# Roots by ScalarE's square root and VectorE's reciprocal in the last batch of a graph-attention kernel, batch 14 normalised by GpSimd, and a shorter flag

## The chip, the cores and the metric

One NeuronCore of a Trainium2 chip. The metric is device time in microseconds (us), the median over several executions.

## The reference

There are 16 batches of 512 rows with 128 features (`x`, float32) and a 512x512 int32 matrix `adj` of zeros and ones for each batch. For one batch, cut to what matters:

```python
e_struct = einsum('bid,bjd,rd->bijr', x, x, a_rel)          # 5 relation types
e_time   = einsum('bijt,rt->bijr', cos(adj[..., None] * time_w), t_rel)
e        = leaky_relu(e_struct + e_time, 0.2)
sel      = e at relation clip(adj - 1, 0, 4)
alpha    = softmax(where((adj >= 1) & (adj <= 5), sel, -9e15), axis=-1)
y        = x + einsum('bij,bjd->bid', alpha, x)
out      = (y - mean(y)) / sqrt(var(y) + 1e-5)              # over the 128 features
```

The kernel computes this by a fast way for an `adj` of zeros and ones, and keeps a general way (five relation types, any row) behind a flag. The flag is set when a row's extreme score or its sum of exponentials lies where the fast way may not be used. With the inputs of this case the flag is zero, and the general way is branched over.

## The kernel before, in words

A batch is four tiles of 128 rows. For each tile TensorE makes 128x512 scores (three passes over split operands), ScalarE and VectorE add the `adj` term, take the row extreme and the leaky slope, ScalarE takes the exponential with its row sum, TensorE transposes the 128x512 weights (L500), ScalarE copies them out of PSUM (`copy_pT`, L658), and TensorE multiplies them with `x` (`weigh`, L513: for each tile four float32 products of 128 columns, each of which shows as two passes in the trace). VectorE scales by the inverse sum and adds `x` (`residual`, L902; in the last batch `last_y`, L925), and takes the row's statistics (`bn_stats` L909 and L930, `bn_aggr` L917 and L937). GpSimd then adds epsilon, takes the negative mean (`variance`, L390 and L391), raises to the power -0.5 (`root`, L396) and applies both to the four tiles (`normal`, L402). SyncE stores the batch (`store`, L298).

The order on each engine is written out by hand; every wait is on a semaphore, and each engine's instructions are issued in the order of the program. The batches are staged over each other: while batch b is weighed, batch b+1 is scored. Each semaphore wait stands in front of the instruction that needs it, and what follows it on that engine waits too.

The end differs. GpSimd takes the root of batch 14 (L396) and one product more, `late_shift` (L428, the negative mean times the root). `late_normal` on ScalarE (L669) then applies scale and shift to the four tiles, and SyncE stores the batch in one piece of 256 KB (L327). The last batch, 15, goes tile by tile on VectorE: `last_y`, `last_stats`, `last_moments`, then `last_variance` (L942, adds epsilon), then `last_root` on GpSimd (L408, the power) for tiles 0 and 1 together, tile 2 and tile 3. Tiles 0 and 1 are normalised by ScalarE (L738, with `last_first_shift`, L948) and stored from ScalarE's queue (L741). Tiles 2 and 3 are normalised by VectorE (`last_normal`, L954) and stored from SyncE's queue (L330).

The flag is made beside it: `off_a` and `off_b` (L1043, L1045, L1049) are built from the row extremes before the last batch's statistics. `off_c` is built from the row sums and `off_a` by two instructions (L1071, L1073). Then a maximum of `off_b` and `off_c` (L1076), a maximum along the row to one column (L1078), a product with a column of ones on TensorE that adds the 128 partitions into one number (L575), and a conversion to an integer (`off_int`, L1080). All five engines load that integer into a register (SyncE L337, TensorE L577), and branch on it (SyncE L338, TensorE L578). SyncE then waits for all eight store semaphores (L334), and the kernel ends when the engines have drained and met.

ScalarE's functions come from tables. The kernel loads the table for the sine at L673 and the one for the exponential at L677, each time with an otherwise unused activation of one column that makes the load come early.

Of the kernel before, what the change touches and what calls it, by code (L numbers as in the profile page):

```python
# [5 lines left out]
def gnn_resnorm_kernel(  # L6
# [55 lines left out]
    with ctx:  # L62
# [60 lines left out]
        late_shift = sb("late_shift", [P, NT], f32)  # L123
# [9 lines left out]
        off_row = sb("off_row", [P, 1], f32)  # L133
# [87 lines left out]
        last_var_ready = sem("last_var_ready")  # L221
        rstd_ready = sem("rstd_ready")
        y_ready = sem("y_ready")
        late_y_ready = sem("late_y_ready")
        shift_ready = sem("shift_ready")
        last_stats_ready = sem("last_stats_ready")
        last_moments_ready = sem("last_moments_ready")
        first_shift_ready = sem("first_shift_ready")
# [40 lines left out]
        def _(sp):  # L269
# [56 lines left out]
            sp.wait_ge(late_y_ready, NT)  # L326
            sp.dma_start(out_v[LAST - 1], y_sb[k][:]).then_inc(stored[k], 16)  # L327
# [4 lines left out]
            def all_stored():  # L332
                for k in range(YBUF):
                    sp.wait_ge(stored[k], 16 * (B // YBUF) + (16 if k == LAST % YBUF else 0))  # L334
# [15 lines left out]
        def _(pool):  # L350
# [54 lines left out]
            def last_root(lo, hi):  # L405
                k = LAST % 2
                pool.wait_ge(last_var_ready, hi - 1)
                nc.gpsimd.tensor_tensor(rstd[k][:, lo:hi], var_eps[k][:, lo:hi], half_neg[:, lo:hi],  # L408
                                        ALU.pow).then_inc(rstd_ready, 1)

# [16 lines left out]
            k = (LAST - 1) % 2  # L427
            nc.gpsimd.tensor_tensor(late_shift[:], neg_mean[k][:], rstd[k][:], ALU.mult).then_inc(shift_ready, 1)  # L428
            last_root(0, 2)
            last_root(2, 3)  # L430
            last_root(3, 4)
# [16 lines left out]
        def _(pe):  # L448
# [126 lines left out]
            nc.tensor.matmul(xT_ps[0:1, 0, 0:1], off_row[:], ones_col[:], start=True, stop=True).then_inc(off_sum, 1)  # L575
# [30 lines left out]
        def _(act):  # L606
# [58 lines left out]
            def late_normal(b):  # L665
                k, ky = b % 2, b % YBUF
                act.wait_ge(shift_ready, 1)
                for t in range(NT):
                    nc.scalar.activation(y_sb[ky][:, t, :], y_sb[ky][:, t, :], ACT.Identity, bias=late_shift[:, t:t + 1],  # L669
                                         scale=rstd[k][:, t:t + 1]).then_inc(late_y_ready, 1)  # L670

            act.wait_ge(ones_ready, 2)
# [61 lines left out]
            late_normal(LAST - 1)  # L734
            k, ky = LAST % 2, LAST % YBUF
            act.wait_ge(first_shift_ready, 1)
            for t in range(2):
                nc.scalar.activation(y_sb[ky][:, t, :], y_sb[ky][:, t, :], ACT.Identity, bias=first_shift[:, t:t + 1],  # L738
                                     scale=rstd[k][:, t:t + 1]).then_inc(first_rows_ready, 1)
# [24 lines left out]
        def _(dve):  # L764
# [174 lines left out]
            def last_variance(lo, hi):  # L939
                k = LAST % 2  # L940
                dve.wait_ge(last_moments_ready, hi)
                nc.vector.tensor_scalar(var_eps[k][:, lo:hi], mean_var[k][:, lo:hi, 1], EPS, None,  # L942
                                        ALU.add).then_inc(last_var_ready, 1)

            def last_first_shift():
                k = LAST % 2
                dve.wait_ge(rstd_ready, LAST + 1)
# [3 lines left out]
            def last_normal(t, roots):  # L951
                k, ky = LAST % 2, LAST % YBUF
                dve.wait_ge(rstd_ready, LAST + roots)
# [192 lines left out]
```

## Time and profile before

| What | us |
|---|---|
| Median of 3 runs (lowest, highest) | 144.45 (144.42, 144.85) |
| Time of the profiled execution | 144.49 |
| Its span, from the first to the last instruction | 142.5 |
| TensorE matmul busy | 136.6 (96%) |
| TensorE weight load busy | 123.8 (87%) |
| VectorE busy | 132.8 (93%) |
| ScalarE busy | 131.6 (92%) |
| GpSimd busy | 92.6 (65%) |
| In 136 to 142.5 alone: TensorE, VectorE, ScalarE, GpSimd busy | 1.56, 3.98, 2.48, 2.60 |

The span is what the trace shows; 1.99 us of the execution's time lie outside it. Start times in the rows are from the span's start. The engines are PE (TensorE matmul), PEld (its weight load), DVE (VectorE), ACT (ScalarE), POOL (GpSimd) and SP (SyncE); a name with a q is the sequencer or queue of that engine. The last row of the table says that in the last 6.5 us no engine is busy for much more than half of the time: there the order of waits counts, not the load.

### The profile page before, as it was taken

The numbers are of one execution on the slowest core, as the hardware profiler recorded it, in microseconds if no ns is written. First come the engines' busy times: TensorE is split into PE (matmuls) and PEld (weight loads), VectorE is DVE, ScalarE is ACT, GpSimd is POOL, SyncE is SP. The second block draws the span as 40 slices with busy tenths as digits, with TensorE's granted clock in tenths as the row PEclk, the third lists the DMA queues.
The fourth block names the chain that finished last, engine by engine and source line by source line (L and its number), as shares of the span: only waits on it lengthen the run. The fifth ranks groups of instructions, "written<-read, shape, count | busy, mean of one in ns | idle before, by whom it ended". The sixth has DMA issues, their size and how long they took to land.

```text
span 142.5 us, 3453 instructions
## 1 busy us (share of the span) xinstructions
PE 136.6 (96%) x987; PEld 123.8 (87%) x987; DVE 132.8 (93%) x456; ACT 131.6 (92%) x285; POOL 92.6 (65%) x157
## 2 busy tenths in 40 slices
PE   7999999999999999999999999999999999999950
PEld 7648989989999999999999999999999998999940
DVE  4799999999999999999999999999999989989983
ACT  4799999999999999999999999999999999899851
POOL 2131507736969595986959596895959598751871
PEclk9999999999999999999999999999999999999997
DMA  2999967999989999999999899989684202211025
GB/s 79 317 318 192 328 81 247 224 300 178 348 134 311 207 325 204 327 168 308 191 328 169 287 222 271 237 282 365 207 231 170 74 0 78 74 46 30 5 74 147
DMA packets 52928, 28.80 MB, mean 202 GB/s; under 512 B 28329, under 2 KB 44718, under 8 KB 52910
## 3 DMA queue, kind: packets, MB, share of 16 engines
q1 hardware_dynamic: 52608, 28.45, 75.1%
q8 instruction: 8, 0.13, 0.4%
q10 hardware_dynamic: 302, 0.14, 0.4%
q14 instruction: 10, 0.08, 0.2%
HBM read 24.38 MB, written 4.19 MB: 201 GB/s over the span
## 4 chain that ended last, share of the span: by engine, by line
PE 92%; DVE 4%; DMA 1%; issue 1%; ACT 1%; POOL 0%; DVEq 0%
PE o_ps L513 38%; PE pT_ps L500 19%; PE ring L489 10%; PE ring L490 10%; PE ring L491 10%; PE ring L485 1%; PE ring L513 1%; DMA w_rows<-in_L_gnn_time_w_dram 1%; DVE y_sb L925 1%; PE xT_ps L466 1%; PE o_ps L485 1%; DVE mean_var L937 0%; PE ring L480 0%; DVE theta L782 0%; DVE stats L930 0%
## 5 line engine op out<-in xcount | busy, mean ns | idle before, releaser
L513 PE MATMUL o_ps<-x_sb,pT_sb 128*128 128x128 f32 x480 | 58.8, 275 | 0.0
L513 PEld LDWEIGHTS o_ps<-x_sb,pT_sb 128*128 128x128 f32 x480 | 57.2, 192 | 1.4 <-ACT pT_sb L658 0.2
L650 ACT ACTIVATE p_sb<-e_sb,low_all 128x512 f32<-128x512 f32 x64 | 46.9, 739 | 0.0
L872 DVE CUSTOM_DVE_ANT_0 e_sb<-ring,near_sb 128x512 f32<-128x512 f32 x63 | 42.6, 679 | 1.4
L861 DVE SCALAR_TENSOR_TENSOR near_sb<-adj_sb,ring 128x512 f32<-128x512 int32 x57 | 38.7, 678 | 2.7 <-issue 1.0
L658 ACT COPY pT_sb<-pT_ps 128x512 f32<-128x512 f32 x62 | 37.1, 603 | 2.4 <-PE pT_ps L500 2.1
L643 ACT ACTIVATE ring<-ring,c_lift 128x512 f32<-128x512 f32 x57 | 37.7, 677 | 1.0 <-DVE near_sb L861 0.5
L500 PE MATMUL pT_ps<-ident,p_sb 128*128 128x128 f32 x248 | 36.9, 273 | 0.0
L500 PEld LDWEIGHTS pT_ps<-ident,p_sb 128*128 128x128 f32 x248 | 29.9, 142 | 4.9 <-ACT p_sb L650 0.8
L373 POOL TENSOR_TENSOR halves<-xT_rooted,halves 128x512 fp32r<-128x512 f32 x13 | 16.6, 1277 | 24.3 <-ACT halves L631 24.3
L489 PE MATMUL ring<-halves 128*128 128x512 f32 x60 | 27.5, 458 | 0.0
L402 POOL TENSOR_SCALAR y_sb<-y_sb,neg_mean,rstd 128x128 f32<-128x128 f32 x56 | 24.4, 451 | 1.6
L491 PE MATMUL ring<-halves 128*128 128x512 f32 x60 | 23.6, 393 | 0.0
L490 PE MATMUL ring<-halves 128*128 128x512 f32 x60 | 23.5, 392 | 0.0
L384 POOL TENSOR_SCALAR halves<-halves,a_sign 128x1024 fp32r<-128x1024 f32 x15 | 17.5, 1169 | 7.4 <-DVE halves L880 7.2
L902 DVE SCALAR_TENSOR_TENSOR y_sb<-o_ps,inv_sum,x_sb 128x128 f32<-128x128 f32 x60 | 18.7, 335 | 0.2 <-DVE inv_sum L892 0.2
L909 DVE BATCH_NORM_STATS2 stats<-y_sb 128x6 f32<-128x128 f32 x60 | 16.9, 286 | 0.0
L396 POOL TENSOR_TENSOR rstd<-var_eps,half_neg 128x4 f32<-128x4 f32 x15 | 15.6, 1041 | 0.3
L491 PEld LDWEIGHTS ring<-halves 128*128 128x128 f32 x60 | 11.2, 187 | 2.6
L650 ACT ACTIVATION_READ_ACCUMULATOR p_sb<-e_sb,low_all 128x1 f32 x64 | 13.5, 211 | 0.0
L489 PEld LDWEIGHTS ring<-halves 128*128 128x128 f32 x60 | 11.4, 189 | 0.8 <-POOL halves L384 0.3
L490 PEld LDWEIGHTS ring<-halves 128*128 128x128 f32 x60 | 11.5, 191 | 0.6
(109 smaller groups left out, 111.8 us busy)
## 6 DMA issues: line engine op xcount, KB each, us to landing
adj_sb<-in_adj_dram SPq DMA_DIRECT2D x15, 1024.0 KB, 6.5
x_sb<-in_x_dram SPq DMA_DIRECT2D x15, 256.0 KB, 6.6
out_dram<-y_sb SPq DMA_DIRECT2D x15, 256.0 KB, 5.1
x_blk<-in_x_dram SPq DMA_DIRECT2D x52, 64.0 KB, 5.4
adj_sb<-in_adj_dram SPq DMA_DIRECT2D x4, 256.0 KB, 4.0
x_sb<-in_x_dram SPq DMA_DIRECT2D x2, 128.0 KB, 2.3
out_dram<-y_sb ACTq DMA_DIRECT2D x1, 128.0 KB, 1.9
out_dram<-y_sb SPq DMA_DIRECT2D x1, 128.0 KB, 1.9
```

Of the source, the lines that this page charges most:

```text
L402: nc.gpsimd.tensor_scalar(y_sb[ky][:, t, :], y_sb[ky][:, t, :], neg_mean[k][:, t:t + 1], rstd[k][:, t:t + 1], ALU.add, ALU.mult).then_inc( ...
L489: nc.tensor.matmul(to, rest, hv[:, 2, :], start=True, stop=False)
L490: nc.tensor.matmul(to, high, hv[:, 3, :], start=False, stop=False)
L491: nc.tensor.matmul(to, high, hv[:, 2, :], start=False, stop=True).then_inc(score_done, 1)
L500: last = nc.tensor.transpose(pT_bank(b, t)[:, c, :], p_sb[b % 2][:, t, c, :], ident[:])
L513: last = nc.tensor.matmul(to, pT_sb[b % 2][:, c, t, :], x_sb[b % XBUF][:, c, :], start=(c == 0), stop=(c == NT - 1))
L643: nc.scalar.activation(to, score_bank(b, t), ACT.Relu, bias=c_lift[:], scale=LIFT).then_inc(lift_ready, 1)
L650: nc.scalar.activation(p_sb[k][:, t, :, :].rearrange("p c q -> p (c q)"), e_sb[k][:, t, :], ACT.Exp, bias=low_all[:, at:at + 1], scale=-1. ...
L658: nc.scalar.copy(pT_sb[b % 2][:, :, t, :], pT_bank(b, t)[:]).then_inc(pT_ready, 1)
L861: nc.vector.scalar_tensor_tensor(near, adj_sb[b % ADJBUF][:, t, :], -1.0, term, ALU.add, ALU.add).then_inc(adj_added, 1)
L872: nc.vector.tensor_tensor_reduce(out=e_sb[k][:, t, :], in0=score_bank(b, t), in1=near_sb[at % NEARBUF][:], scale=-SLOPE * BIG, scalar=3.0e ...
L902: nc.vector.scalar_tensor_tensor(y_sb[ky][:, t, :], o_ps[k][:, t, :], inv_sum[k][:, t:t + 1], x_sb[b % XBUF][:, t, :], ALU.mult, ALU.add). ...
```

## The change

Batch 14 is normalised by GpSimd's `normal` as all batches before it, and stored in two pieces of 128 KB, each when its two tiles are done. For batch 15 ScalarE takes the square root of variance plus epsilon (`deviation`, three instructions, after a new table load that an activation of one column calls), VectorE takes the reciprocal (`last_inverse`, three instructions), and the additions of epsilon and GpSimd's powers go. The order of `last_first_shift`, the moments and `last_y` on VectorE changes. `off_c` is built by one instruction, the maximum of `off_b` and `off_c` and that along the row go. Two products with the column of ones, over 64 columns each, add `off_b` and `off_c` over the partitions into one row of 64 numbers in PSUM, and one maximum over this row gives `off_int`. One memset is added at the start (`eps_col`), for which ScalarE's first activation waits as well.

```diff
@@ SyncE, the end
             k = (LAST - 1) % YBUF
-            sp.wait_ge(late_y_ready, NT)
-            sp.dma_start(out_v[LAST - 1], y_sb[k][:]).then_inc(stored[k], 16)
+            for lo in (0, 2):
+                sp.wait_ge(y_ready, NT * (LAST - 1) + lo + 2)
+                sp.dma_start(out_v[LAST - 1][:, lo:lo + 2], y_sb[k][:, lo:lo + 2]).then_inc(stored[k], 16)
@@ SyncE, all_stored: the semaphore of batch 14's buffer too is awaited at one more DMA
-                    sp.wait_ge(stored[k], 16 * (B // YBUF) + (16 if k == LAST % YBUF else 0))
+                    sp.wait_ge(stored[k], 16 * (B // YBUF) + (16 if k in ((LAST - 1) % YBUF, LAST % YBUF) else 0))
@@ GpSimd, the end
             variance(LAST - 1)
             root(LAST - 1)
-            k = (LAST - 1) % 2
-            nc.gpsimd.tensor_tensor(late_shift[:], neg_mean[k][:], rstd[k][:], ALU.mult).then_inc(shift_ready, 1)
-            last_root(0, 2)
-            last_root(2, 3)
-            last_root(3, 4)
+            normal(LAST - 1)
@@ TensorE, the end
             pe.wait_ge(off_ready, 1)
-            nc.tensor.matmul(xT_ps[0:1, 0, 0:1], off_row[:], ones_col[:], start=True, stop=True).then_inc(off_sum, 1)
+            pe.wait_ge(off_step, 3)
+            to = xT_ps[0:1, 0, 0:B * NT]
+            nc.tensor.matmul(to, ones_col[:], off_b[:], start=True, stop=False)
+            nc.tensor.matmul(to, ones_col[:], off_c[:], start=False, stop=True).then_inc(off_sum, 1)
@@ ScalarE
-            def late_normal(b): ...
+            def deviation(lo, hi):
+                act.wait_ge(last_moments_ready, hi)
+                nc.scalar.activation(spread[:, lo:hi], mean_var[LAST % 2][:, lo:hi, 1], ACT.Sqrt,
+                                     bias=eps_col[:]).then_inc(spread_ready, 1)
+
+            def first_normal(t):
+                k, ky = LAST % 2, LAST % YBUF
+                act.wait_ge(first_shift_ready, 1)
+                nc.scalar.activation(y_sb[ky][:, t, :], y_sb[ky][:, t, :], ACT.Identity, bias=first_shift[:, t:t + 1],
+                                     scale=rstd[k][:, t:t + 1]).then_inc(first_rows_ready, 1)
-            act.wait_ge(ones_ready, 2)
+            act.wait_ge(ones_ready, 3)
@@ ScalarE, the end
             for t in range(NT):
                 copy_pT(LAST, t)
-            late_normal(LAST - 1)
-            ...
-            for t in range(2):
-                nc.scalar.activation(y_sb[ky][:, t, :], ..., ACT.Identity, bias=first_shift[:, t:t + 1], ...)
+            nc.scalar.activation(table[:, 0:1], ones_col[:], ACT.Sqrt).then_inc(table_ready, 1)
+            deviation(0, 2)
+            first_normal(0)
+            deviation(2, 3)
+            first_normal(1)
+            deviation(3, 4)
             act.wait_ge(first_rows_ready, 2)
             act.dma_start(out_v[LAST][:, 0:2], y_sb[ky][:, 0:2]).then_inc(stored[ky], 16)
@@ VectorE
-            def last_variance(lo, hi): ...
+            def last_inverse(lo, hi, spreads):
+                k = LAST % 2
+                dve.wait_ge(spread_ready, spreads)
+                if lo == 0:
+                    dve.wait_ge(y_ready, NT * (LAST - 1))
+                nc.vector.reciprocal(rstd[k][:, lo:hi], spread[:, lo:hi]).then_inc(last_inverse_ready, 1)
+            nc.vector.memset(eps_col[:], EPS).then_inc(ones_ready, 1)
@@ VectorE, the end
             last_y(0)
             last_stats(0)
+            last_moments(0)
             last_y(1)
             last_stats(1)
-            last_moments(0)
             last_moments(1)
-            last_variance(0, 2)
             last_y(2)
+            last_inverse(0, 2, 1)
+            last_first_shift()
             last_stats(2)
+            last_y(3)
             last_moments(2)
-            last_variance(2, 3)
-            last_y(3)
             last_stats(3)
-            last_first_shift()
             last_moments(3)
-            last_variance(3, 4)
-            last_normal(2, 2)
-            nc.vector.tensor_scalar(off_c[:], sum_all[:], N - 0.5, None, ALU.is_lt).then_inc(off_step, 1)
-            nc.vector.tensor_tensor(off_c[:], off_c[:], off_a[:], ALU.is_gt).then_inc(off_step, 1)
-            last_normal(3, 3)
-            nc.vector.tensor_tensor(off_a[:], off_b[:], off_c[:], ALU.max).then_inc(off_step, 1)
-            nc.vector.reduce_max(off_row[:], off_a[:], axis=AX.X).then_inc(off_ready, 1)
+            last_inverse(2, 3, 2)
+            last_normal(2)
+            last_inverse(3, 4, 3)
+            last_normal(3)
+            nc.vector.scalar_tensor_tensor(off_c[:], sum_all[:], N - 0.5, off_a[:], ALU.is_lt,
+                                           ALU.is_gt).then_inc(off_ready, 1)
             dve.wait_ge(off_sum, 1)
-            nc.vector.tensor_copy(off_int[:], xT_ps[0:1, 0, 0:1]).then_inc(off_known, 1)
+            nc.vector.reduce_max(off_int[:], xT_ps[0:1, 0, 0:B * NT], axis=AX.X).then_inc(off_known, 1)
```

## Rows read from the trace of the kernel before

**Rows 1.** The page's part 4: shares of the chain that ended last, by engine.
```profile
PE 92%; DVE 4%; DMA 1%; issue 1%; ACT 1%; POOL 0%; DVEq 0%
```

**Rows 2.** Chain that ended last, 125 to 143 us: start, us, engine, tile, line.
```profile
138.87 0.60 POOL rstd L408
139.49 0.35 DVE y_sb L954
...
140.01 0.23 DVE off_row L1078
...
140.28 0.20 PE xT_ps L575 x2
...
140.51 0.15 DVE off_int L1080
```

**Rows 3.** Sequencers after the flag, by line: ns min/median/max, first and last start.
```profile
L577 PEldq TENSOR_LOAD <-off_int x1: 627/627/627, 140.7 to 140.7; - x1
...
L578 PEldq COMPARE_BRANCH  x1: 471/471/471, 141.7 to 141.7; - x1
...
L334 SPq EVENT_SEMAPHORE  x4: 17/28/28, 141.8 to 142.1; - x4
...
L62 PEldq DRAIN  x1: 71/71/71, 142.2 to 142.2; - x1
```

**Rows 4.** Waits of SyncE's queue, from 137 us: us, times, longest.
```profile
SPq L62 <- PEq L62: 0.2, 1, 0.2
```

**Rows 5.** Timeline, the last stores' issues: start, us, queue, line.
```profile
138.56 0.37 SPq L327 DMA_DIRECT2D out_dram<-y_sb  x1
...
139.38 0.43 ACTq L741 DMA_DIRECT2D out_dram<-y_sb  x1
139.87 0.37 SPq L330 DMA_DIRECT2D out_dram<-y_sb  x1
```

**Rows 6.** The page's part 6: the last store, KB, us to landing.
```profile
out_dram<-y_sb SPq DMA_DIRECT2D x1, 128.0 KB, 1.9
```

**Rows 7.** Timeline of VectorE in the last batch.
```profile
135.69 0.35 DVE L925 SCALAR_TENSOR_TENSOR y_sb<-ring,inv_sum,x_sb 128x128 f32<-128x128 f32 x1 [0.23 <-PE ring L513]
...
138.09 0.29 DVE L930 BATCH_NORM_STATS2 stats<-y_sb 128x6 f32<-128x128 f32 x1
138.30 0.14 DVE L948 SCALAR_TENSOR_TENSOR first_shift<-mean_var,rstd 128x2 f32<-128x2 f32 x1
138.42 0.18 DVE L937 BATCH_NORM_AGGREGATE mean_var<-stats 128x2 f32<-128x6 f32 x1
```

**Rows 8.** Chain that ended last, 24 passes of weighing in a row.
```profile
129.32 2.68 PE o_ps L513 x24
```

**Rows 9.** Timeline of ScalarE, both table loads' surroundings and the end.
```profile
3.87 0.35 ACT L663 ACTIVATE turns<-theta,quarter_turn 5x64 f32<-5x64 f32 x1 [0.37 <-DVE theta L783]
...
4.38 0.46 ACT L615 ACTIVATE whole<-o_ps,a_scaled 128x256 f32<-128x256 f32 x1
4.86 1.28 ACT L677 ACT_TABLE_LOAD   x1
6.15 0.20 ACT L677 ACTIVATE table<-ones_col 128x1 f32<-128x1 f32 x1
...
134.31 0.60 ACT L658 COPY pT_sb<-xT_ps 128x512 f32<-128x512 f32 x1
...
136.88 1.65 ACT L669 ACTIVATE y_sb<-y_sb,late_shift,rstd 128x128 f32<-128x128 f32 x4 [1.96 <-POOL late_shift L428]
```

**Rows 10.** Timeline of GpSimd, batch 13's normalising and batch 14's shift.
```profile
133.08 1.75 POOL L402 TENSOR_SCALAR y_sb<-y_sb,neg_mean,rstd 128x128 f32<-128x128 f32 x4
...
136.62 0.22 POOL L428 TENSOR_TENSOR late_shift<-neg_mean,rstd 128x4 f32<-128x4 f32 x1
```

**Rows 11.** VectorE's instructions grouped by line: busy us, mean ns.
```profile
L837 DVE RECIPROCAL root_inv<-root 128x1 f32<-128x1 f32 x1 | 0.2, 164 | 0.0
```

**Rows 12.** The page's part 3: fetches of instructions, packets, MB, share of 16 DMA engines.
```profile
q8 instruction: 8, 0.13, 0.4%
```

More of the change, by code:

```diff
@@ L122, in gnn_resnorm_kernel @@
         rstd = [sb(f"rstd{k}", [P, NT], f32) for k in range(2)]
-        late_shift = sb("late_shift", [P, NT], f32)
+        spread = sb("spread", [P, NT], f32)
+        eps_col = sb("eps_col", [P, 1], f32)
         first_shift = sb("first_shift", [P, 2], f32)
@@ L132, in gnn_resnorm_kernel @@
         off_c = sb("off_c", [P, B * NT], f32)
-        off_row = sb("off_row", [P, 1], f32)
         off_int = sb("off_int", [1, 1], i32)
@@ L220, in gnn_resnorm_kernel @@
         var_ready = sem("var_ready")
-        last_var_ready = sem("last_var_ready")
         rstd_ready = sem("rstd_ready")
         y_ready = sem("y_ready")
-        late_y_ready = sem("late_y_ready")
-        shift_ready = sem("shift_ready")
         last_stats_ready = sem("last_stats_ready")
         last_moments_ready = sem("last_moments_ready")
+        spread_ready = sem("spread_ready")
+        last_inverse_ready = sem("last_inverse_ready")
         first_shift_ready = sem("first_shift_ready")
@@ L403, in normal @@
                                             rstd[k][:, t:t + 1], ALU.add, ALU.mult).then_inc(y_ready, 1)
[L405 to L409, printed above, removed]
             for b in range(B):
@@ L663, in cosines @@
                 nc.scalar.activation(turns[:], theta[:], ACT.Sin, bias=quarter_turn[:], scale=-1.0).then_inc(cos_ready, 1)
[L665 to L670, printed above, removed]
-            act.wait_ge(ones_ready, 2)
+            def deviation(lo, hi):
[8 more added lines that the diff above has]
+            act.wait_ge(ones_ready, 3)
             nc.scalar.activation(table[:, 0:1], ones_col[:], ACT.Sin).then_inc(table_ready, 1)
@@ L733, in _ @@
                 copy_pT(LAST, t)
-            late_normal(LAST - 1)
-            k, ky = LAST % 2, LAST % YBUF
-            act.wait_ge(first_shift_ready, 1)
-            for t in range(2):
-                nc.scalar.activation(y_sb[ky][:, t, :], y_sb[ky][:, t, :], ACT.Identity, bias=first_shift[:, t:t + 1],
-                                     scale=rstd[k][:, t:t + 1]).then_inc(first_rows_ready, 1)
+            nc.scalar.activation(table[:, 0:1], ones_col[:], ACT.Sqrt).then_inc(table_ready, 1)
[4 more added lines that the diff above has]
+            deviation(3, 4)
+            ky = LAST % YBUF
             act.wait_ge(first_rows_ready, 2)
@@ L937, in last_moments, with last_normal @@
                 nc.vector.bn_aggr(mean_var[k][:, t, :], stats[k][:, t, :]).then_inc(last_moments_ready, 1)
-            def last_variance(lo, hi):
+            def last_inverse(lo, hi, spreads):
                 k = LAST % 2
-                dve.wait_ge(last_moments_ready, hi)
-                nc.vector.tensor_scalar(var_eps[k][:, lo:hi], mean_var[k][:, lo:hi, 1], EPS, None,
-                                        ALU.add).then_inc(last_var_ready, 1)
+                dve.wait_ge(spread_ready, spreads)
+                if lo == 0:
+                    dve.wait_ge(y_ready, NT * (LAST - 1))
+                nc.vector.reciprocal(rstd[k][:, lo:hi], spread[:, lo:hi]).then_inc(last_inverse_ready, 1)
             def last_first_shift():
                 k = LAST % 2
-                dve.wait_ge(rstd_ready, LAST + 1)
+                dve.wait_ge(last_inverse_ready, 1)
                 nc.vector.scalar_tensor_tensor(first_shift[:], mean_var[k][:, 0:2, 0], -1.0, rstd[k][:, 0:2], ALU.mult,
                                                ALU.mult).then_inc(first_shift_ready, 1)
-            def last_normal(t, roots):
+            def last_normal(t):
                 k, ky = LAST % 2, LAST % YBUF
-                dve.wait_ge(rstd_ready, LAST + roots)
+                dve.wait_ge(last_inverse_ready, t)
                 nc.vector.tensor_scalar(y_sb[ky][:, t, :], y_sb[ky][:, t, :], mean_var[k][:, t, 0:1],
```

3 lines of the change are left out of this document (removed).

## The prediction

> **What bounds the kernel now.** I read the page's chain first, then that chain in order of time, then the sequencers, the stores and each engine's timeline of the last 8 us. TensorE makes 92% of the chain [rows 1]: up to about 137.4 us the kernel is a full TensorE pipeline, and no edit but the one memset at the start lies in it. What is left to win is the tail behind the last product. There the chain [rows 2] reads: GpSimd's power for tile 3 (138.87 to 139.47), `last_normal` of tile 3 (139.49 to 139.84), the rest of the flag's work on VectorE to 140.24, TensorE to 140.48, and `off_int` from 140.51 to 140.66. From there nothing computes, but the span goes on to 142.5. TensorE's sequencer loads the integer (0.63 us), branches at 141.7 for 0.47 us and drains at 142.2 [rows 3], and SyncE's last wait is for TensorE [rows 4]. So flag known to end is 1.86 us of fixed work, and the flag sets the end.
>
> The stores are the second candidate. The last one is issued at 139.87 [rows 5] and lands 1.9 us later [rows 6], at 141.8. SyncE's four waits on the stores are passed from 141.8 to 142.1 in even steps [rows 3], so the stores are about 0.3 us early. Both paths hang on the same instruction, `last_normal` of tile 3. The question is how much earlier it comes, and how much earlier the flag follows.
>
> **The change part by part, in times of the profiled execution.** Rules of pace first. On one engine a dependent instruction starts 0.03 to 0.04 us after the end of its source: statistics 138.09 + 0.29 = 138.38, moments at 138.42 [rows 7]. From engine to engine it is about the same here: the power ends at 139.47, the normalising starts at 139.49 [rows 2]. An independent instruction starts before its forerunner's end: `first_shift` 0.21 after the statistics [rows 7].
>
> *ScalarE's new work.* Its last copy ends at 134.91 [rows 9]. A table load takes 1.28 us and starts at once behind an activation (4.38 + 0.46 = 4.84, load at 4.86), and the one-column activation follows at once and takes 0.20 us [rows 9]. That gives 134.93 to 136.21, then 136.42. ScalarE was idle here until 136.88, so this is hidden, with 0.2 us to spare before the first variances (below). `deviation` is not in the trace. Its floor is 0.20 us, one column with no pointer as bias, its ceiling 0.35 us, a sine over 64 columns with a bias pointer [rows 9]. It has the pointer, but one or two columns: from the ceiling I take off 64 columns at 1 ns (512 columns take 0.60 us, [rows 9]) and use 0.285.
>
> *Tiles 0 and 1.* TensorE paces `last_y`: 24 passes take 2.68 us [rows 8], so 8 passes, one tile, 0.89. Tile 1's y starts at 135.69, straight behind TensorE [rows 7]; tile 2 can start at 136.58, tile 3 at 137.47. Statistics of tile 1 end at 136.36, its moments at 136.58. `deviation(0, 2)` runs 136.62 to 136.90. The reciprocal, 0.16 us for one column [rows 11], runs 136.94 to 137.10 (its second wait, on batch 13's normalising, is long over at 134.83, [rows 10]), `first_shift` 137.14 to 137.28, statistics of tile 2 137.26 to 137.55. Tile 3's y starts at 137.47, exactly when TensorE allows it: so the new waits of VectorE cost it nothing as long as `deviation` is ready by 136.9. Before, tile 3's y came at 137.71.
>
> *Tiles 2 and 3.* Moments of tile 2 end at 137.90, statistics of tile 3 run to 138.15, its moments 138.18 to 138.37. ScalarE: `first_normal(0)` from 137.32; `deviation` of tile 2 137.94 to 138.23; `first_normal(1)` starts 138.14, before that ends; one such normalising holds back the next instruction by a step of 0.39 (four take 1.65, the last 0.48, [rows 9]), so `deviation` of tile 3, whose moments are there at 138.40, starts at 138.53 and ends at 138.82. That is 0.13 us lost to the queue. VectorE: reciprocal to 139.00, `last_normal` of tile 3 139.04 to 139.38. Before it ended at 139.84: 0.46 us won, of which 0.23 come from the tile's earlier moments and the rest from a power of 0.60 and an addition that become a root, a reciprocal and a short wait.
>
> *The flag.* `off_c` starts 0.26 behind the start of that normalising, 139.30, and takes 0.23 (as the reduction over as many columns, L1078 [rows 2]), to 139.53. TensorE then runs four passes of 64 columns in place of two of one column. A 128-column pass takes 0.112 us [rows 8], so I take 0.056 for 64. Before, the two passes took 0.20 [rows 2]; with four it is 0.16 + 4 x 0.056 = 0.39. Bounds: 0.20 if columns were free, 0.16 + 4 x 0.112 = 0.61 if 64 cost as much as 128. A start 0.05 behind `off_c` gives 139.58 to 139.97. The last maximum reads 64 numbers of PSUM on one partition. The floor is the conversion's 0.15, the ceiling the 128-partition reduction's 0.23 [rows 2]; I take 0.21: 140.01 to 140.22. For two second waits (TensorE's, the reciprocal's) I add 0.03. Flag at 140.25 instead of 140.66: 0.41 us won. The three VectorE instructions that went would have given 0.5; the wider product and maximum take some 0.25 back.
>
> *Stores.* GpSimd starts batch 14's four tiles at 136.62, where the shift stood, and needs 1.75 us [rows 10]: pieces ready at 137.5 and 138.4, SyncE idle and free for both (0.37 us each, [rows 5]). The old single piece was issued at 138.56. VectorE reads and writes beside GpSimd here; batch 13's four normalisings stood beside VectorE's statistics in the same way and took the same 1.75, so I price this at nothing. Tiles 0 and 1 go at 138.65 (before 139.38), the last at 139.41 (before 139.87). With 1.9 us it lands at 141.3; SyncE comes to its last wait 0.41 us earlier, at 141.7. The stores stay hidden with 0.4 us in hand, and bound the further gain.
>
> *The start.* The memset is VectorE's shortest instruction, before its own wait for GpSimd's numbers, and ScalarE's first activation stands behind a 1.28 us table load anyway: nothing.
>
> Sum: 0.41 off the flag, all of which reaches the end. The profiled execution would go from 144.49 to 144.08; the median of the runs is 0.04 lower, so 144.05.
>
> **Rivals.** *(a) The root's table comes late; slower.* The order on VectorE puts the reciprocal of tiles 0 and 1 ahead of the statistics of tile 2 and the y of tile 3. If ScalarE is not ready at 136.62, all that follows waits with it. The break-even lies 0.5 us later. If a load were to cost as much again before or after it, the one-column activation would be out of the way at 137.70, 1.1 us late; carried through the same steps (y of tile 3 at 138.59) the flag comes at 141.36, the kernel at 145.15. Against it: the row has 1.28 us with no gap on either side [rows 9]. The Trainium skill ("ScalarE: Activation LUTs", What ACT_TABLE_LOAD costs) puts a drain of 1.38 us beside the 1.28 us load, 2.66 us in all for every switch to another set; by that figure this rival is the forecast. Chance 0.06.
>
> *(b) ScalarE does not overlap a root and a normalising.* Then `first_normal(1)` starts at 138.26 and `deviation` of tile 3 at 138.75: 0.22 us later than worked out, and with it everything behind. For it: no row shows two different functions back to back on SBUF operands; against it, the copies, activations and exponentials of the body do overlap. Gain 0.19, 144.26. Chance 0.18.
>
> *(c) Code moves.* TensorE's branch of 0.47 us is the last step before the end [rows 3], and the change adds instructions ahead of it and takes some from others. If its target is already at hand, the end is SyncE's own, 0.1 us sooner; if a block of instructions has first to be fetched, it waits for a transfer of about 1.1 us (0.4% of 16 engines' 142.5 us over 8 blocks, [rows 12]), 145.1. The Trainium skill ("Runtime: NRT & Kernel Launch", Instruction fetch mechanics) says that a taken branch out of the fetched blocks stalls for such a fetch; no stall of that size is in this trace. Chance of the stall 0.07.
>
> *(d) Nothing reaches the end* because the stores land later than worked out: two more pieces in front. They would have to be 0.8 us later than 141.3; chance 0.03, about 144.45.
>
> **How the numbers follow.** Forecast 0.66, its own range 143.85 to 144.25 from the bounds of root, products and maximum. 0.3% is 0.43 us, about what a measurement of this kernel can tell from no change, and the forecast lies right beside it: I give 0.33 to either side, raise the faster side to 0.40 because ScalarE's queue (0.13) and the product (0.19 between value and floor) have more room below than above, and leave the same side 0.26. With (b) and (d) "same" comes to 0.47, with (a) and (c) "slower" to 0.13. The range 143.75 to 144.60 leaves out (a), (c) and the corners.
>
> **What would show it.** `last_normal` of tile 3 ending near 139.4; the four passes near 0.4 us; a table load of 1.28 us between 134.9 and 136.3 with no wait of the first `deviation` on it; y of tile 3 near 137.5; 1.86 us from the flag to the end. Wrong would be a wait of VectorE for `spread` above 0.1 us ahead of tile 2's statistics, a second table load between root and normalising, or SyncE waiting on a store after its branch.

## The result and the profile after

The median is 143.79 us (143.76 to 144.53, 7 runs) against 144.54 (144.42 to 146.77, 7 runs) for the kernel before in the same session: ratio 0.9935, interval 0.9909 to 0.9962, so about 0.65% faster. (Runs of a slower state, here the one of 146.77, stand in no ratio.) The time lies in the predicted range (143.75 to 144.60), but the likeliest case was put at 144.05, and "no change that can be measured" had been given 0.47 against 0.40 for "faster". Of some 0.7 us gained, the sum had 0.41.

Executions of either kernel differ at their start by up to some 1 us: over all profiles of this document the last product of weighing ends between 137.35 and 138.34. In the first profile of the changed kernel (144.53 us) two passes there took longer, and everything behind them stood 0.73 us later:

```profile
4.98 1.19 PE L470 MATMUL ring<-whole 128*128 128x256 f32 x2
```

In the kernel before the same two passes are this row:

```profile
4.99 0.67 PE L480 MATMUL ring<-whole 128*128 128x256 f32 x2
```

So the kernels are compared by parts that do not hold the start. The **tail** is the time from the end of the last product of weighing to the end of the span. **Outside** is the mean, over all runs of a kernel, of its time less its span. The lowest time of each kernel is given too. Before, the last product ends at 137.37 (first row below) in a span of 142.52 by the trace, a tail of 5.16; outside is 1.93 to 1.95, by session.

```profile
136.31 1.06 PE L513 MATMUL pT_ps<-x_sb,pT_sb 128*128 128x128 f32 x8
```

A second profile of the changed kernel unchanged (time 144.28, span 142.48, a start 0.48 us later than in the profile before) has the steps of the prediction. Timeline, start and duration:

```profile
135.41 1.28 ACT L731 ACT_TABLE_LOAD   x1
...
136.70 0.20 ACT L731 ACTIVATE table<-ones_col 128x1 f32<-128x1 f32 x1
136.79 1.06 PE L503 MATMUL pT_ps<-x_sb,pT_sb 128*128 128x128 f32 x8
...
137.09 0.29 ACT L660 ACTIVATE spread<-mean_var,eps_col 128x2 f32<-128x2 f32 x1 [0.19 <-DVE mean_var L935]
...
137.42 0.17 DVE L942 RECIPROCAL rstd<-spread 128x2 f32<-128x2 f32 x1
137.62 0.19 DVE L947 SCALAR_TENSOR_TENSOR first_shift<-mean_var,rstd 128x2 f32<-128x2 f32 x1
...
137.95 0.35 DVE L923 SCALAR_TENSOR_TENSOR y_sb<-pT_ps,inv_sum,x_sb 128x128 f32<-128x128 f32 x1
...
138.63 0.48 ACT L666 ACTIVATE y_sb<-y_sb,first_shift,rstd 128x128 f32<-128x128 f32 x1
...
139.01 0.28 ACT L660 ACTIVATE spread<-mean_var,eps_col 128x1 f32<-128x1 f32 x1
...
139.52 0.35 DVE L953 TENSOR_SCALAR y_sb<-y_sb,mean_var,rstd 128x128 f32<-128x128 f32 x1
139.78 0.22 DVE L1071 SCALAR_TENSOR_TENSOR off_c<-sum_all,off_a 128x64 f32<-128x64 f32 x1
139.90 0.37 SPq L330 DMA_DIRECT2D out_dram<-y_sb  x1
...
140.05 0.27 PE L567 MATMUL xT_ps<-off_b,ones_col 128*1 128x64 f32 x2 [2.21 <-DVE off_c L1071]
...
140.48 0.21 DVE L1074 TENSOR_REDUCE off_int<-xT_ps 1x1 int32<-1x64 f32 x1 [0.48 <-PE xT_ps L568]
```

With 0.48 taken off, the y of tile 3 starts at 137.47, the last root at 138.53, `last_normal` of tile 3 at 139.04, `off_c` at 139.30, and the flag is known at 140.21. The prediction had 137.47, 138.53, 139.04, 139.30 and 140.25. From the last product on, the flag comes 0.45 us sooner than in [rows 2]. The tail is 4.63 in this profile and 4.64 in the first, 0.52 less than before. So 0.07 us more were won behind the flag. There the sequencers read, by line, in ns, start in us:

```profile
L337 SPq TENSOR_LOAD <-off_int x1: 535/535/535, 140.7 to 140.7; - x1
...
L570 PEldq TENSOR_LOAD <-off_int x1: 542/542/542, 140.7 to 140.7; - x1
...
L571 PEldq COMPARE_BRANCH  x1: 471/471/471, 141.7 to 141.7; - x1
```

TensorE's branch is that of [rows 3], its load is 0.085 shorter. SyncE's load is 0.081 shorter than in the kernel before:

```profile
L337 SPq TENSOR_LOAD <-off_int x1: 616/616/616, 140.7 to 140.7; - x1
```

And outside is 1.79, where the profile before had 1.97 and its runs 1.94. Tail and outside together give 0.52 + 0.15 = 0.67, and the lowest times are 144.42 and 143.76, 0.66 apart.

### The profile page after: what moved, and what is told of

Read it like the earlier page. It is cut to its first block, busy times and chain, and to the rows that moved or that the text cites. A ratio compares the mean times of both kernels' runs of the same rounds, so it can differ in the third digit from the quotient of the medians.

```text
span 142.7 us, 3459 instructions
## 1 busy us (share of the span) xinstructions
PE 137.7 (96%) x989; PEld 124.6 (87%) x989; DVE 132.4 (93%) x454; ACT 132.3 (93%) x286; POOL 92.2 (65%) x157
## 4 chain that ended last, share of the span: by engine, by line
PE 95%; DVE 3%; issue 0%; ACT 0%; DVEq 0%
PE o_ps L503 38%; PE pT_ps L490 19%; PE ring L479 10%; PE ring L480 10%; PE ring L481 10%; PE pT_ps L447 2%; PE ring L475 1%; DVE y_sb L923 1%; PE ring L470 1%; PE xT_ps L456 1%; DVE stats L928 1%; PE o_ps L475 1%; PE ring L503 1%; DVE y_sb L953 0%; PE ring L472 0%; PE pT_ps L442 0%
## 5 line engine op out<-in xcount | busy, mean ns | idle before, releaser
L402 POOL TENSOR_SCALAR y_sb<-y_sb,neg_mean,rstd 128x128 f32<-128x128 f32 x60 | 26.1, 451 | 1.7
```

The lines of the kernel that those rows point to most:

```text
L402: nc.gpsimd.tensor_scalar(y_sb[ky][:, t, :], y_sb[ky][:, t, :], neg_mean[k][:, t:t + 1], rstd[k][:, t:t + 1], ALU.add, ALU.mult).then_inc( ...
```

## The experiments

All ratios are to the kernel before, whose runs are of the same session.

### The change again, and its parts

**The change again**, unchanged.

> The changed kernel unchanged, for a second profile. In the first one the float32 products on the split operands' first batch (4.98 us, two passes of 256 columns) took 1.19 us instead of 0.67 and everything behind stood 0.73 us later, and that execution took 144.53 while the other six took 143.8. Theory A (a lengthening at the start that some executions have, of either kernel): this profile has 0.67 there, last_normal of tile 3 ends near 139.4, off_int near 140.2, span 142.0, ratio 0.994 to 0.996. Theory B (the change made the start slower): the 1.19 comes back.

Ratio 0.9948 (0.9928 to 0.9968), lowest 143.75, tail 4.63, outside 1.79. The 0.67 us for the two passes came back. The long ones are not the change's: in the profile of the next run, whose start is that of the kernel before, they are long too:

```profile
5.12 1.06 PE L480 MATMUL ring<-whole 128*128 128x256 f32 x2
```

But the profile of the change run again has its own delay, 0.66 us of waiting ahead of them, and a span of 142.5 instead of the expected 142.0; the lengthening at the start has more than one form.

**The flag alone.** The kernel before with this part:

```diff
-            (two instructions for off_c, two maxima, one product of one column, a conversion)
+            nc.vector.scalar_tensor_tensor(off_c[:], sum_all[:], N - 0.5, off_a[:], ALU.is_lt, ALU.is_gt)   # behind last_normal(3)
+            (two products over 64 columns, one maximum of 64 numbers)
```

> The kernel before with the flag's part alone (off_c by one instruction behind the last normalising, two products over 64 columns, one maximum). Theory A (the gain comes from the roots; the flag's edit only exchanges instructions): off_c 139.75 to 139.98, products 140.02 to 140.41, off_int ends 140.66 as before, ratio 1.000 within 0.002. Rival (the flag's edit brings the part of the gain that the prediction missed, 0.3 us of the 0.75): ratio 0.998 or less, with a shorter time from off_int to the end or outside the span.

Ratio 1.0005 (0.9981 to 1.0029), tail 5.16, outside 2.04 where the kernel before had 1.94 in the same session. The flag's edit alone gains nothing.

**The old flag in the changed kernel.**

> The changed kernel with the flag as before (two instructions for off_c between the normalisings, two maxima, one product of one column, conversion). Theory A: last_normal of tile 3 ends at 139.39 (start as in the kernel before), off_int ends near 140.2, ratio 0.995 like the whole change. Rival (the flag's edit carries 0.3 us): ratio 0.997.

Ratio 0.9967 (0.9949 to 0.9984), lowest 144.02, tail 4.91: 0.28 us of the gain are missing, as this run's rival said, though the same edit alone had gained nothing. VectorE's timeline shows why:

```profile
138.46 0.34 DVE L951 TENSOR_SCALAR y_sb<-y_sb,mean_var,rstd 128x128 f32<-128x128 f32 x1
138.72 0.18 DVE L1067 TENSOR_SCALAR off_c<-sum_all 128x64 f32<-128x64 f32 x1
138.94 0.22 DVE L1069 TENSOR_TENSOR off_c<-off_c,off_a 128x64 f32<-128x64 f32 x1
139.08 0.15 DVE L940 RECIPROCAL rstd<-spread 128x1 f32<-128x1 f32 x1
139.27 0.35 DVE L951 TENSOR_SCALAR y_sb<-y_sb,mean_var,rstd 128x128 f32<-128x128 f32 x1
```

The two steps of `off_c` stand ahead of the reciprocal of tile 3 and hold it to 139.08; in the change it starts at 138.82 on the same scale (the last product's end at 137.35). In the kernel before they stood in a wait for GpSimd's power and were free; with the flag's edit alone that wait lies bare, 0.45 us of it:

```profile
140.46 0.34 DVE L957 TENSOR_SCALAR y_sb<-y_sb,mean_var,rstd 128x128 f32<-128x128 f32 x1 [0.45 <-POOL rstd L408]
```

With the roots sooner that wait is gone and the same two instructions cost 0.25: `last_normal` of tile 3 starts at 139.27 instead of 139.02. The flag's edit is worth nothing alone and 0.28 behind the roots.

**Batch 14 on GpSimd alone.** The kernel before with `normal(LAST - 1)` ahead of the three `last_root` and the two stores.

> The kernel before with batch 14 normalised by GpSimd and stored in two pieces, and nothing else: the last batch's powers now stand behind four normalisings on GpSimd (from 138.4 us on). For the tail both theories agree: powers 138.4 to 139.1, 139.6, 140.2, last_normal of tile 3 ends near 140.6 instead of 139.84, tail 5.9 instead of 5.15, ratio 1.004 to 1.006. For the time outside the span (before 1.94, changed 1.79; the square root's table was shown not to make it): theory A, that ScalarE no longer normalises batch 14, or its two stores, make it: 1.79 here. Theory B, that GpSimd's powers at the end make it: 1.94 here.

Ratio 1.0029 (1.0008 to 1.0050), tail 5.93, outside 1.93: slower, and theory A on the time outside the span falls.

**The change without the move of batch 14.** The changed kernel, its shorter flag included, with batch 14 back on ScalarE, `late_normal` behind the first root, stored in one piece.

> The changed kernel with batch 14 back on ScalarE (late_normal behind the first root, ahead of the normalising of tile 0) and stored in one piece. Theory A (the roots can go to ScalarE only because batch 14 left it; its four normalisings are 1.6 us of that queue): the root of tile 2 waits till 138.85, that of tile 3 till 139.4, last_normal of tile 3 ends at 140.3 instead of 139.39, tail 5.5, ratio 1.001 to 1.003. Rival (ScalarE has room for both): tail below 5.0. Outside the span: 1.94 if batch 14 on ScalarE makes the difference, 1.79 if the absence of GpSimd's powers at the end does.

Ratio 1.0005 (0.9978 to 1.0031), tail 5.42, outside 1.81. VectorE waits 0.71 us for ScalarE:

```profile
139.18 0.28 ACT L670 ACTIVATE spread<-mean_var,eps_col 128x1 f32<-128x1 f32 x1
...
139.49 0.16 DVE L953 RECIPROCAL rstd<-spread 128x1 f32<-128x1 f32 x1 [0.71 <-ACT spread L670]
```

So the tail is 5.16 with the flag alone, 5.93 with batch 14 alone, 5.42 with the roots and the flag, 4.91 with the roots and batch 14, and 4.63 with all, against 5.16 before. The roots with neither of the others were not run.

### What the order on ScalarE and VectorE costs

**Late roots**, a test of rival (a):

```diff
             nc.scalar.activation(table[:, 0:1], ones_col[:], ACT.Sqrt).then_inc(table_ready, 1)
+            for n in range(6):
+                nc.scalar.activation(e_k[n // 4][:, ...], ident[:], ACT.Identity).then_inc(table_ready, 1)
             deviation(0, 2)
```

> The changed kernel with six unused activations of 128 columns (0.2 us each) on ScalarE between the table load's activation and the first root: the root of tiles 0 and 1 can start at 137.55 instead of 136.62. Theory A (the reciprocal stands ahead of tile 2's statistics and tile 3's y on VectorE, so a late root delays all of them one for one, with nothing in hand): tile 3's y starts 0.9 us later, tail 5.5 instead of 4.63, 0.2 slower than the kernel before in time (ratio 1.001 to 1.003). Rival (VectorE and the weighing have slack that takes it up): tail below 5.1, ratio at most 0.998.

Ratio 1.0012 (0.9976 to 1.0048), tail 5.78, lowest 144.91.

```profile
136.47 1.29 ACT L733 ACTIVATE e_k<-ident 128x128 f32<-128x128 f32 x6
...
137.98 0.17 DVE L944 RECIPROCAL rstd<-spread 128x2 f32<-128x2 f32 x1 [0.91 <-ACT spread L660]
```

The first reciprocal waits 0.91 us and the tail grows by 1.15, more than theory A had. The mechanism of rival (a) is real, and the delay is passed on in full. The rest is in two longer steps on the path: `first_shift` took 0.35 us instead of 0.19, and the four passes of the flag took 0.56 us from start to end instead of 0.38. For these passes TensorE's granted clock was 0.58 of full speed (2.4 GHz) in the mean, so mostly at the lower of its two levels, where it was 1.00 in the change; TensorE had been idle for 3.2 us ahead of them instead of 2.2. The two rows, from here and from the second profile of the change:

```profile
140.70:141.30 0.60, 0.56 (x4) 0.28 (x4) 0.00 (x0) 0.00 (x0) 0.00 (x0) 0.58 0.76 218
...
140.00:140.43 0.43, 0.38 (x4) 0.20 (x4) 0.00 (x0) 0.00 (x0) 0.00 (x0) 1.00 1.05 300
```

(Stretch; its us; busy us of TensorE, its weight load, VectorE, ScalarE and GpSimd; granted clock; busy share of the DMA engines; GB/s.) What did not occur is the cause that rival (a) names: the table load ends at 136.69 and the next activation starts at 136.70 in the second profile of the change, 1.28 us and nothing behind it. The Trainium skill ("ScalarE: Activation LUTs", What ACT_TABLE_LOAD costs) has a drain of 1.38 us beside the load, 2.66 us in all for every switch to a different set. The load's 1.28 us agree with this trace, the drain does not; the measurement decides, 1.29.

### What sets the end behind the flag

**`off_c` sooner**: in the changed kernel, between the normalisings of tiles 2 and 3.

> The changed kernel with off_c moved from behind the last normalising to between the normalisings of tiles 2 and 3, where VectorE waits for ScalarE's last root. Theory A (the flag sets the end, the stores have 0.4 us in hand): the products run beside the last normalising, off_int is known 0.5 us sooner (near 139.65 instead of 140.2), the span ends 0.4 to 0.5 us sooner, time near 143.3. Rival (the stores set the end, or the part after the flag is not fixed): at most 0.1 us sooner, 143.7.

Ratio 0.9951 (0.9928 to 0.9975), lowest 143.51, tail 4.36. The flag came 0.57 us sooner, the end only 0.27. SyncE's waits, us, times, longest:

```profile
SPq L330 <- DVE y_sb L953: 0.6, 1, 0.6
SPq L334 <- DMA out_dram<-y_sb: 0.2, 1, 0.2
```

SyncE now waits for the stores at the end, so the last store sets the end. Of the 0.4 us that the stores were said to have in hand, about 0.3 were there. SyncE is held up once more: it issues the last store until 139.78, behind the flag (139.62), and begins its load of the flag only then, 0.2 us behind the others:

```profile
L337 SPq TENSOR_LOAD <-off_int x1: 469/469/469, 139.8 to 139.8; - x1
```

**The last root first**: also `deviation(3, 4)` ahead of `first_normal(1)`, `off_c` behind the last reciprocal.

> The changed kernel with ScalarE's last root ahead of its second normalising, and off_c between the last reciprocal and the last normalising on VectorE. From the end of the last product of weighing (137.35 in an execution with the short start) the end took 4.63 us with the change and 4.36 with off_c sooner, where SyncE waited for the last store, issued 2.06 behind that product. Theory A (the last store sets the end now, and ScalarE's queue costs 0.12 us of it): last_normal of tile 3 starts 0.11 us sooner than there (138.93 instead of 139.04), the store with it, tail 4.25, lowest time near 143.4. Rival (the queue on ScalarE costs nothing, VectorE's order sets it): tail 4.36, 143.5.

Ratio 0.9936 (0.9897 to 0.9976), tail 4.62. `last_normal` of tile 3 did start 0.12 us sooner behind the last product, and yet the tail is 0.26 longer than with `off_c` sooner alone:

```profile
139.01 0.34 DVE L953 TENSOR_SCALAR y_sb<-y_sb,mean_var,rstd 128x128 f32<-128x128 f32 x1
...
139.18 0.50 ACTq L739 DMA_DIRECT2D out_dram<-y_sb  x1
...
139.38 0.37 SPq L330 DMA_DIRECT2D out_dram<-y_sb  x1
```

ScalarE's store goes out 0.2 us ahead of the last one, where it had 0.77 before, both move 128 KB, and SyncE waits 0.5 us for the stores instead of 0.2. From the issue of the last store to the end of SyncE's wait for it, it is 2.2 us here and 1.85 with `off_c` sooner. ScalarE's queue does cost about the 0.13 us of the prediction, but giving them back delays a store that matters as much.

**The last two tiles stored apart** (64 KB each), on top of that, and then with ScalarE's order of the change:

```diff
-            sp.wait_ge(last_y_ready, 2)
-            sp.dma_start(out_v[LAST][:, 2:4], y_sb[k][:, 2:4]).then_inc(stored[k], 16)
+            for t in (2, 3):
+                sp.wait_ge(last_y_ready, t - 1)
+                sp.dma_start(out_v[LAST][:, t:t + 1], y_sb[k][:, t:t + 1]).then_inc(stored[k], 16)
```

> As the run before, with tiles 2 and 3 of the last batch stored apart (64 KB each), tile 2 as soon as it is normalised. Theory A (the last store's time to landing has a part by size, 0.45 us for 128 KB): the last piece lands 0.2 us sooner after its issue, 1.65 instead of 1.85 us; tail 4.05 to 4.1. Rival (time to landing is fixed, about 1.85 us): no gain; if SyncE's issue of tile 2 (0.37 us) holds back that of tile 3, a loss of 0.1.

Ratio 0.9918 (0.9884 to 0.9951), lowest 143.64, tail 4.46.

> The changed kernel with off_c between the normalisings of tiles 2 and 3 and the last two tiles stored apart (64 KB each), ScalarE's order as in the change, so that its store stays early. With off_c sooner alone the tail was 4.36 and SyncE waited for a last store that landed 1.85 us after its issue; with ScalarE's store 0.5 us later the landing took 2.2. Theory A (size and company of the last store set its landing): landing 1.65, tail 4.15, lowest time near 143.3. Rival (SyncE's queue, which issues two stores of 0.37 to 0.45 us one after the other, takes it back): tail 4.36 or more.

Ratio 0.9920 (0.9891 to 0.9949), lowest 143.46, tail 4.33. SyncE waits for no store any more in either, and yet the tail falls by 0.03 only against `off_c` sooner. In the second of them the loads of the flag have grown, TensorE's from 0.56 to 0.77 us and SyncE's from 0.47 to 0.64, which takes back what the wait for the store had cost:

```profile
L571 PEldq TENSOR_LOAD <-off_int x1: 767/767/767, 139.7 to 139.7; - x1
L338 SPq TENSOR_LOAD <-off_int x1: 639/639/639, 139.9 to 139.9; - x1
```

Both theories miss this. This last kernel is the quickest of all by its lowest time, 0.3 us under the change, though the intervals of the ratios overlap.

**One piece for batch 14** in the changed kernel.

> The changed kernel with batch 14 stored in one piece of 256 KB when its four tiles are ready. Theory A (the stores have 0.3 to 0.4 us in hand, the flag sets the end): the piece goes at 138.4 (on the scale where the last product ends at 137.35), ScalarE's store and the last one queue behind it and land 0.2 to 0.3 us later, tail 4.63 to 4.7, ratio 0.995. Rival (the two pieces carry part of the gain): tail 4.8 or more. Outside the span: 1.79 if the second store makes no difference, 1.94 if it does.

Ratio 0.9976 (0.9948 to 1.0003), tail 4.91, outside 1.79. The flag is known as early as in the change (2.85 us behind the last product in both), SyncE waits for no store, but TensorE's load takes 0.82 instead of 0.54 us, and SyncE's 0.77 instead of 0.54:

```profile
L569 PEldq TENSOR_LOAD <-off_int x1: 816/816/816, 140.4 to 140.4; - x1
```

The two pieces of batch 14, which the prediction priced as hidden, are worth 0.27 us.

**No last stores.**

> The changed kernel without the two stores of the last batch (that batch's output is left unwritten), all waits on its rows kept. All engines' loads of the flag took 0.63 us in the kernel before, 0.55 in the change, 0.77 to 0.87 with batch 14 in one piece, each while stores moved data. Theory A (the register load is longer while stores are under way, so the stores reach the end through it even where they land in time): loads of 0.45 us or less, flag to end 1.65 instead of 1.79, tail 4.5. Rival (the load's time has nothing to do with the stores): 0.55, tail 4.63.

Ratio 0.9950 (0.9925 to 0.9975), tail 4.59, outside 1.81; TensorE's and SyncE's loads:

```profile
L568 PEldq TENSOR_LOAD <-off_int x1: 482/482/482, 141.2 to 141.2; - x1
...
L335 SPq TENSOR_LOAD <-off_int x1: 465/465/465, 141.2 to 141.2; - x1
...
L334 SPq EVENT_SEMAPHORE  x1: 17/17/17, 141.2 to 141.2; - x1
```

With no store under way these loads take 0.47 to 0.48 us where the change has 0.54, but not below 0.45, and the tail loses 0.04, not 0.14. The direction is the theory's, the size is less than half of it. Part of the difference is the run's own: with the store gone, SyncE's wait for the flag (L334) stands as an instruction of its own ahead of the load, which starts 0.09 us behind the flag instead of 0.03.

How long the load takes goes with how busy the DMA engines still are half a us behind the flag. Over all 19 profiles, by the share of a stretch from 0.5 to 0.7 us behind the end of `off_int`:

| DMA engines busy | TensorE's load, us | Kernels |
|---|---|---|
| 0.00 | 0.48, 0.49 | no last stores, late roots |
| 0.37 to 0.51 | 0.51 to 0.56 | the change (both profiles), late powers, late products, old flag, without batch 14's move, old roots beside |
| 0.66 | 0.56 | `off_c` sooner |
| 0.73 to 0.81 | 0.62 to 0.64 | before, flag alone, square root's table, epsilon at the start |
| 0.91 | 0.65 | batch 14 alone |
| 1.04 | 0.69 to 0.82 | last root first, the two with the last tiles apart, one piece |

Five of these stretches, in the order no last stores, late roots, the change, before, one piece (the last two columns are the DMA engines' share and GB/s; a share just above 1 is all engines busy):

```profile
141.65:141.85 0.20, 0.00 (x0) 0.00 (x0) 0.00 (x0) 0.00 (x0) 0.00 (x0) 1.00 0.00 0
...
142.05:142.25 0.20, 0.00 (x0) 0.00 (x0) 0.00 (x0) 0.00 (x0) 0.00 (x0) 0.50 0.00 0
...
141.19:141.39 0.20, 0.00 (x0) 0.00 (x0) 0.00 (x0) 0.00 (x0) 0.00 (x0) 0.50 0.46 126
...
141.16:141.36 0.20, 0.00 (x0) 0.00 (x0) 0.00 (x0) 0.00 (x0) 0.00 (x0) 0.50 0.77 215
...
140.83:141.03 0.20, 0.00 (x0) 0.00 (x0) 0.00 (x0) 0.00 (x0) 0.00 (x0) 1.00 1.04 289
```

With late roots both stores of the last batch are under way, but their data has moved by then, and the load is as short as without them. Between the kernel before and the change the last store keeps its distance to the flag; what has moved is ScalarE's store, issued 0.77 us ahead of the last one instead of 0.49 [rows 5]. That this is what shortened the load there was not tested by itself. That stores lengthen the load is shown by the two runs that edit only them, this one and the one piece; that it is their data still moving late in the load is read from the profiles, and the reason is open.

### What stands outside the span

All kernels with the change's edit at the start had 1.77 to 1.84, and the four without it 1.93 to 2.04: before, flag alone, batch 14 alone, and the next one. **The square root's table** in the kernel before:

> The kernel before with nothing but the unused activation by the square root (and with it the table load) in ScalarE's idle time behind its last copy. The time outside the span is 1.95 us for the kernel before (mean of its executions), 1.79 for the changed one and 1.80 with the old flag. Theory A (the table that is left on ScalarE at the end makes the difference, 0.16 us of the gain): outside 1.80, span unchanged, ratio 0.999. Rival (GpSimd's work or the stores at the end make it): outside 1.95, ratio 1.000.

Ratio 0.9972 (0.9940 to 1.0004), outside 1.94, tail 5.16: not the table.

**Late powers** and **late products** on GpSimd in the changed kernel:

> The changed kernel with two unused powers of one column on GpSimd behind its last normalising (138.4 to about 139.5, as the last batch's powers stood in the kernel before). All kernels with powers there have 1.93 to 2.04 us outside the span, all without 1.77 to 1.84. Theory A (late powers on GpSimd cost 0.15 us outside the span, though nothing waits for them): outside 1.94, span as in the change (tail 4.63), ratio 0.9955. Rival (something else that goes with them, such as VectorE's additions of epsilon or the semaphores): outside 1.79.

> The changed kernel with four unused products of four columns on GpSimd in the same place, 0.2 us each. Theory A1 (the power itself makes it, not the hour of GpSimd's last instruction): outside 1.79. Theory A2 (any GpSimd work that ends near 139.5 does): outside 1.94. Tail 4.63 in both.

Outside 1.79 and 1.81, tails 4.65 and 4.64, ratios 0.9945 (0.9921 to 0.9970) and 0.9960 (0.9939 to 0.9982): neither the power nor the hour of GpSimd's last work.

**Epsilon at the start**, the kernel before with only

```diff
+        eps_col = sb("eps_col", [P, 1], f32)
+            nc.vector.memset(eps_col[:], EPS).then_inc(ones_ready, 1)
-            act.wait_ge(ones_ready, 2)
+            act.wait_ge(ones_ready, 3)
```

> The kernel before with the one edit of the change at its start: the column of epsilon (unused here), its memset on VectorE, and ScalarE's first activation waiting for it. Every kernel without this edit had 1.92 to 2.04 us outside the span, every kernel with it 1.77 to 1.84. Theory A (the edit at the start, or what it shifts in memory, makes the 0.15): outside 1.79. Rival (the old roots at the end make it): outside 1.94. Tail 5.15 in both.

Outside 1.79 (10 runs; its neighbours, the kernel before, 1.95 in 19), tail 5.16, lowest 144.27 against 144.37. **The old roots beside the new ones:**

> The changed kernel that also does the old roots, unused: VectorE's additions of epsilon and GpSimd's three powers that wait for them. Theory A (the edit at the start): outside 1.79. Rival (the old roots as a whole, with the waits of GpSimd on VectorE): outside 1.94. The additions stand in VectorE's queue behind the first shift and the reciprocals and cost about 0.1 us each where they stand on the path: tail 4.8.

Outside 1.78, tail 4.83, ratio 0.9969 (0.9940 to 0.9998). The 0.15 us come from the edit at the start, which nobody would have made for its own sake. Its memset is 0.06 us of VectorE ahead of a wait, as in the prediction:

```profile
0.97 0.06 DVE L960 MEMSET eps_col<- 128x1 f32 x1
```

Whether the memset, the wait or the four bytes that shift the buffers behind them do it was not taken apart. The flag alone, which has none of the three, has 0.10 more than the kernel before, so this time moves with other edits too. The ratio of the kernel with epsilon at the start, 0.9998 (0.9973 to 1.0023), does not show the 0.15, as its runs differ by more at their start.

## Why the prediction was right or wrong

- *Bound and path.* Right, as far as the profiles tell: they differ up to the last product as executions of one kernel do, and the flag set the end in both kernels. Behind the flag the path was read too narrowly. The prediction has TensorE's branch as the last step before the end, with SyncE's own end 0.1 us sooner. In the kernel before with the square root's table that branch took 0.365 us instead of 0.471, with a load as long as before, and the tail stayed at 5.16: SyncE's own steps end as late as TensorE's, and both hang on the load.

```profile
L578 PEldq COMPARE_BRANCH  x1: 365/365/365, 141.7 to 141.7; - x1
```

- *ScalarE's new work.* Right: load 1.28, root 0.28 to 0.29 (0.285 predicted), nothing waited for the table.
- *Tiles 0 to 3.* Right to 0.01 us at each start named, but for `first_shift`, 0.19 long instead of 0.14, and the normalising of tile 0 behind it, 0.05 late, which moved nothing else. ScalarE's queue cost the 0.13 predicted, so rival (b) did not occur: the root of tile 3 started 0.38 behind the normalising ahead of it.
- *The flag.* Right: `off_c` 0.22, the four passes 0.38 (0.39), the maximum 0.21. The remark that the shorter flag gives back half of what it saves missed what it does for `last_normal` of tile 3: the two old steps of `off_c` were free before and would have cost 0.25 now.
- *The step that failed* is "so flag known to end is 1.86 us of fixed work" together with "the profiled execution would go from 144.49 to 144.08", which took the 1.97 us outside its span as constant. Both are terms of the sum, and both shrank: the first by 0.07, to 1.79, with a shorter register load (0.54 for 0.62 on SyncE, 0.54 for 0.63 on TensorE), the second by 0.15, with the edit that *The start* priced at nothing. With the 0.04 by which the flag beat its own value (0.45 for 0.41) this is the difference between 0.41 and 0.67; by medians of the first session, 0.75, the rest is in the executions' starts.
- *Stores.* Hidden in their landing, as said, with about 0.3 us in hand instead of 0.4, by the run that used it up. Not hidden in the register load: there the two pieces carry 0.27.
- *Rivals.* (a) has the mechanism right and the cause absent; (c) did not occur in either form: TensorE's branch took 0.37 or 0.47 us in every profile, far from the 1.1 us of a fetch, and where it took 0.37 nothing was gained; (d) did not occur.
- *Chances and range.* The forecast of 0.41 us lay at the bound of 0.43 that a measurement was said to tell, and "no change" was preferred on a sum with two terms whose constancy had not been asked about. Both were taken from one profile each, with no bounds. That the range holds the measured time all the same is luck: its bounds came from the root, the products and the maximum, which were right, and the time lies 0.04 us inside it.

## What to carry to other kernels

Behind the last computing instruction there is a part that is easily called fixed; here 3.8 us of 144, and 0.22 of it moved with the edits. Bound it like any other term, and watch what runs beside it, since a store that lands in time can still lengthen a register load. And when a wait disappears, look for the instructions that had been put into it: they are on the path now, and an edit that gains nothing or loses alone can gain beside the others.

## What the runs showed that had not been expected

The load of one integer into TensorE's register took 0.48 to 0.82 us, and the longer, the busier the DMA engines still were half a us behind the flag (0.00 to 1.04). An execution's time outside its span depended on an edit of 0.06 us at the start (1.79 against 1.94). Two stores of 128 KB issued 0.2 us apart made SyncE wait 0.3 us longer than when they were 0.8 apart. Four small passes on TensorE took 0.56 us at a mean granted clock of 0.58, and 0.38 at 1.00.
